# The negated mean of a layer norm: one VectorE reduction in place of a GpSimd product and a GpSimd subtraction

## The diff under test

VectorE writes minus the mean into `nm` with a reduction over an axis of one element, ahead of the reduction that adds epsilon to the variance, and signals it on a semaphore of its own. GpSimd waits for both, raises to the power, and multiplies `nm` in place; its subtraction from zero is gone.

```diff
+        s_mean = [sem(f"mean_negated_{u}") for u in range(6)]
...
                 r, shift = rs[:, u, t:t + tiles], nm[:, u, t:t + tiles]
+                pool.wait_ge(s_mean[u], n)
                 pool.wait_ge(s_var[u], n)
                 last = v.tensor_tensor(r, ve[:, u, t:t + tiles], mhalf[:, :].to_broadcast([P, tiles]), ALU.pow)
                 me.wait(me.did(last))
-                me.wait(me.did(v.tensor_tensor(shift, mv[:, u, t:t + tiles, 0], r, ALU.mult)))
-                last = v.tensor_tensor(shift, zero[:, :].to_broadcast([P, tiles]), shift, ALU.subtract)
-                last.then_inc(s_rstd[u], 1)
+                v.tensor_tensor(shift, shift, r, ALU.mult).then_inc(s_rstd[u], 1)
...
                 me.wait(me.did(last))
                 span = slice(t, t + len(tiles))
+                v.tensor_reduce(nm[:, u, span], mv[:, u, span, 0:1], AX_X, ALU.add, negate=True).then_inc(s_mean[u], 1)
                 v.tensor_reduce(ve[:, u, span], mv[:, u, span, 1:3], AX_X, ALU.add).then_inc(s_var[u], 1)
```

## What the kernel has to compute

```python
def _layernorm(x, axis=-1, eps=1e-05):
    m = jnp.mean(x, axis=axis, keepdims=True)
    v = jnp.var(x, axis=axis, keepdims=True)
    return (x - m) / jnp.sqrt(v + eps)
...
x = x + 0.5 * _L0_ffn_ref(_layernorm(x), ...)     # 128 -> 352 -> 128, operands quantised to FP4
x = x + _L0_attn_ref(_layernorm(x), ...)          # linear attention, 16 heads, and a feed-forward part
x = x + 0.5 * _L0_ffn_ref(_layernorm(x), ...)
x = x + 0.5 * _L1_ffn_ref(_layernorm(x), ...)     # 128 -> 512 -> 128
x = x + _L1_attn_ref(_layernorm(x), ...)          # causal softmax attention, 16 heads
x = x + 0.5 * _L1_ffn_ref(_layernorm(x), ...)
```

## The kernel as it stood

| | |
|---|---|
| three runs | 495.86, 516.27 and 517.2 us |
| the profiled execution's own time | 497.09 us |
| its span on the slowest core, core 3 | 495.4 us |
| spans of the eight cores | 485.7 to 495.4 us |
| busy on core 3: PE, DVE, ACT, POOL | 420.7, 344.8, 275.4, 278.1 us |
| instructions: PE, DVE, ACT, POOL | 3835, 867, 588, 571 |
| chain that ended last | PE 51%, DVE 19%, POOL 12%, ACT 6%, issue 5%, DMA 4% |

### Its profile

One profiled execution on the slowest core, in us unless ns is written; L12 is line 12 of the kernel. 1 busy time (PEld: TensorE's weight loads), 2 busy tenths in 40 slices (PEclk: granted clock), 3 DMA queues, 4 the chain that ended last, 5 costly groups with the idle time before them and its releaser, 6 DMA issues.

```text
span 495.4 us, 10683 instructions; the slowest of 8 cores (485.7 to 495.4 us)
## 1 busy us (share of the span) xinstructions
PE 420.7 (85%) x3835; PEld 305.2 (62%) x3835; DVE 344.8 (70%) x867; ACT 275.4 (56%) x588; POOL 278.1 (56%) x571
## 2 busy tenths in 40 slices
PE   0567899999999898799998998796897789888985
PEld 0235555555458787677876877574555456656874
DVE  6886578877437538598879888654675757999531
ACT  1363366555435376496957785766572644744542
POOL 2898656776100234659668789999767366212120
PEclk9995599999999999899999999999897969999997
DMA  8715200000000000000000000015143312400000
GB/s 185 201 22 111 27 0 1 1 0 2 0 0 1 2 0 1 3 0 2 1 0 2 2 15 1 1 18 96 18 86 63 54 19 51 66 3 4 5 3 11
DMA packets 25463, 13.33 MB, mean 27 GB/s; under 512 B 12378, under 2 KB 24642, under 8 KB 25412
## 3 DMA queue, kind: packets, MB, share of 16 engines
q1 hardware_dynamic: 24884, 12.29, 12.8%
q10 hardware_dynamic: 528, 0.36, 0.4%
HBM read 10.39 MB, written 2.11 MB: 25 GB/s over the span
## 4 chain that ended last, share of the span: by engine, by line
PE 51%; DVE 19%; POOL 12%; ACT 6%; issue 5%; DMA 4%; SPq 3%; ACTq 0%; POOLq 0%; DVEq 0%
PE psum L1691 5%; PE psum L1772 5%; PE psum L1825 5%; PE psum L1910 5%; DVE arena L1604 5%; PE psum L2073 4%; PE psum L1717 4%; PE psum L1756 4%; DMA arena<-scr_key_parts 3%; PE psum L1924 2%; POOL rs L903 2%; DVE arena L1482 2%; ACT arena L1174 2%; DVE arena L1626 2%; DVE arena L1525 2%
## 5 line engine op out<-in xcount | busy, mean ns | idle before, releaser
L903 POOL TENSOR_TENSOR rs<-ve,mhalf 128x2 f32<-128x2 f32 (+1 forms) x58 | 40.4, 697 | 72.0 <-DVE ve L1427 72.0
L1604 DVE TENSOR_REDUCE arena<-psum 128x2 f32<-128x1024 f32 x40 | 47.4, 1221 | 14.9 <-PE psum L2019 9.7
L1054 POOL TENSOR_SCALAR_AFFINE_SELECT arena<-arena 16x32 f32<-16x32 f32 x128 | 22.0, 203 | 52.3 <-ACT arena L1335 51.8
L1335 ACT ACTIVATE arena<-psum 128x832 f32<-128x832 f32 (+2 forms) x40 | 34.7, 894 | 27.6 <-PE psum L2051 27.6
L914 POOL TENSOR_TENSOR hv<-hv,hm 128x352 f32<-128x352 f32 x32 | 29.8, 951 | 30.9 <-ACT hm L1091 30.8
L1691 PE MATMUL psum<-WguT,xqT 128*128 128x352 f32 x128 | 45.7, 503 | 1.0 <-ACT xqT L1114 1.0
L2073 PE MATMUL psum<-arena 128*64 128x64 f32 (+7 forms) x1152 | 45.2, 233 | 1.3 <-DVE arena L1631 0.9
L2073 PEld LDWEIGHTS psum<-arena 128*64 128x64 f32 x1152 | 40.5, 143 | 5.8 <-issue 2.9
L1691 PEld LDWEIGHTS psum<-WguT,xqT 128*128 128x128 f32 x128 | 25.8, 210 | 15.4 <-issue 5.1
L1825 PE MATMUL psum<-arena 128*128 128x256 f32 x128 | 32.2, 387 | 0.9 <-DVE arena L1525 0.9
L1910 PE MATMUL psum<-arena 128*128 128x128 f32 x256 | 32.8, 287 | 0.0
(11 more groups left out here) (185 smaller groups left out, 1049.7 us busy)
## 6 DMA issues: line engine op xcount, KB each, us to landing
scr_key_parts<-arena SPq DMA_DIRECT2D x8, 192.0 KB, 2.8
arena<-scr_key_parts SPq DMA_DIRECT2D x8, 192.0 KB
arena<-scr_key_parts SPq DMA_DIRECT2D x8, 128.0 KB
X<-in_L_attn_src_dram SPq DMA_DIRECT2D x3, 256.0 KB, 5.7
arena<-in_c_key_rows_dram SPq DMA_DIRECT2D x8, 80.0 KB
arena<-in_L_attn_Wk_dram SPq DMA_DIRECT2D x1, 512.0 KB, 6.1
arena<-in_L_attn_Wq_dram SPq DMA_DIRECT2D x1, 512.0 KB, 6.9
arena<-in_L_attn_Wv_dram SPq DMA_DIRECT2D x1, 512.0 KB, 9.0
```

Of the source, the lines that this page charges most:

```text
L903: last = v.tensor_tensor(r, ve[:, u, t:t + tiles], mhalf[:, :].to_broadcast([P, tiles]), ALU.pow)
L1335: v.activation(pr[slot(n)][:, :, 0:w], both(("scores", n))[0][:, :, 0:w], ACT.Exp).then_inc(s_p, 1)
L1604: v.tensor_reduce(MXP[:, (HGROUPS * qd + g) % 2, :, m], both(("max", qd, g, m))[0], AX_X, ALU.max).then_inc(s_mxd, 1)
```

## Expected

The prediction gave TensorE half of the chain that ended last, VectorE 19%, GpSimd 12%. Fourteen norms at 0.15 us, 2.1 us, off the profiled execution's 497.1 us left 495.0 us, range 489 to 500 us.

## Measured

Change in run time: -0.77%.

| | before | after |
|---|---|---|
| median of 20 runs each | 511.04 us | 508.64 us |
| lowest and highest | 495.21, 520.74 us | 491.86, 534.79 us |
| ratio, after to before | | 0.9923, 95% interval 0.9894 to 0.9953 |
| instructions of DVE, POOL | 867, 571 | 925, 513 |

In 11 of the 20 executions of each kernel one or both dies had a lower granted clock and the time was 508 us or more, some 20 us longer; the medians contain these, the ratio is made from the other nine, the undisturbed ones (495.21 to 499.9 us before, 491.86 to 495.18 us after). Of 496 us the ratio is a gain of 3.8 us, with 2.3 to 5.3 us as its interval. The change is faster, by less than 2%. GpSimd has 58 instructions fewer, one for each norm: its product stays, now of `nm` instead of the mean, and only its subtraction is gone.

The account below looks back on a forecast made before the run.

Parts of the forecast that it names:

- the base: Starting time of the whole kernel: the profiled execution's 497.1 us, from which 2.1 us were taken to reach 495.0 us.
- The hand-over is 0.27 us shorter on GpSimd: In each norm, product to subtraction on GpSimd, with ScalarE starting behind it: the change takes away these 0.27 us.
- VectorE pays up to 0.16 us: In each norm, VectorE's added reduction ahead of the variance's costs at most about 0.16 us, less if the two overlap.
- Fourteen norms on the path, 2.1 us in sum: The power's 2% of the chain, about 10 us, means 14 of 58 norms, each gaining 0.15 us: 2.1 us.
- GpSimd's relief and VectorE's load were set equal: Off-path norms: GpSimd's 0.27 us shorter queue gains, VectorE's 0.16 us takes back; taken as equal.
- The strongest way to the other side: VectorE's chain share holds most added reductions, GpSimd's saving falls idle: 9 us more, 506 us; slower by over 2%, chance 0.04.

## Afterwards

### Why the prediction was wrong

The forecast was 495.0 us, 2.1 us less than before, with 489 to 500 us as the range; the measured median of 508.64 us lies outside it. The step that failed is the base: the 495.0 us were reckoned from the profiled execution's 497.1 us, although the table of before held two more runs at 516 and 517 us. The kernel has two groups of times, some 20 us apart (495 to 500 and 509 to 521 us before, 492 to 495 and 508 us or more after), and a range for the median had to reach over both. The direction, and the chance of 0.91 for a move within 2%, were right.

**The main cause of the gain.** The kernel became 3.8 us faster (ratio 0.9923, interval 0.9894 to 0.9953) because GpSimd has one instruction less in each norm. With that removal alone (which leaves out the minus sign), and no work added to VectorE, it took 491.85 us beside 496.31 us. At an equal granted clock the mean core gained 2.2 us (an estimate from the spans and clocks of all runs, standard error 0.2 us); with one subtraction put back into GpSimd's queue, behind the signal to ScalarE, 0.7 us were left. So the larger part of the 2.2 us is the length of GpSimd's queue: from 285 to 322 us GpSimd is busy for 33.2 of 37 us on core 3, and each norm that stands in its queue delays the quantised rows that TensorE needs. Four more such subtractions in each norm cost 28.9 us when they stand behind the norm's own signal, and 42.1 us when they stand ahead of it. What remains of the gain came with less time at the lower clock; that the shorter norm brings this is not shown, for the kernel with the subtraction put back had it too and took 0.9929 of before (interval 0.9888 to 0.9971).

**The hand-over is 0.27 us shorter on GpSimd.** Right: product and subtraction started 0.27 us apart, and GpSimd's queue moved forward by about that much at each norm. A bare norm gained 0.14 us from the start of VectorE's aggregate (mean and variance) to ScalarE's, close to the 0.15 us that the sum used.

**VectorE pays up to 0.16 us.** Too much: the two reductions start 0.07 us apart, though each lasts 0.15 us. In the change this part cost nothing that shows: TensorE's 1560th product (326 us) came 256.4 us after its 120th both with it and without it. The Trainium skill, page "VectorE: DVE Perf Modes", section "Two Vector instructions with no wait between them", has as a model that a Vector instruction waits for every earlier one to finish when it is held, as by an input or output that starts in another group of 32 partitions than the one before; here all start at partition 0, and the trace agrees (starts at 306.66 and 306.73 us).

**Fourteen norms on the path, 2.1 us in sum.** This term was mis-sized as well: 2.1 us were forecast, 3.8 measured, with the interval from 2.3 to 5.3 us. That it meets the 2.2 us at an equal clock is luck, since its way to them, 14 bare hand-overs, did not hold. The norms were counted by the power's share of the chain that ended last and priced as if each were a bare hand-over. That count says where a norm lies on the chain, not whether it lies there as a hand-over or as a piece of a full queue, and only in the second case can the whole 0.27 us be gained and VectorE's part be free. Seen from TensorE, the norms gave nothing up to 312 us, where 0.1 us of difference stands between the two kernels; in the 14 us behind it 0.8 us came (0.6 us against six of the eight cores of before), and a kernel with the change in the last 20 norms alone took the same 13.6 us there, one with it in the first 38 alone 14.2 us on six of its eight cores. At the start, where GpSimd is busy for 18.6 of the 20 us from 20 to 40 us, the full queue gave nothing that shows.

**GpSimd's relief and VectorE's load were set equal.** That step failed as well. The first is worth 1.5 of the 2.2 us at an equal clock, the second nothing that shows: with VectorE's reduction alone the time at an equal clock was 0.5 us less than before, not more. GpSimd's 92% of busy time from 300 to 350 us against VectorE's 62% (46.2 and 31.0 of 50 us) could have said so, had the shares been taken by stretch and not over the whole span.

**What the forecast left out: the clock.** Of the profiled gain, 2.3 us came between TensorE's products 1560 and 2160 (326 to 414 us), where the mean core spent 9.4 us at 1.2 GHz after the change and 14.5 us before. Over 44 cores of six kernels, a microsecond at the lower clock costs 0.49 us in this stretch (standard error 0.02; a straight line with a level for each kernel). The 5.1 us less of it are thus 2.5 us, the whole difference; at equal clock the two kernels do not differ there by more than 0.2 us. A kernel with nothing but VectorE's added reductions, which was 0.7 us late at product 1560, also had less of the low clock (11.5 us) and ended 2.0 us ahead in its profile. One profiled execution stands for each kernel, and over all runs the clock is worth less: the mean core spent 35.1 us at 1.2 GHz after the change and 37.8 us before, an estimated 1.0 us of its 3.2 us (489.7 to 486.5 us). So this part is real time, but it isn't shown that the shorter norm is what brings it, and why the drops were fewer is open. Where the rest of the 2.2 us at an equal clock comes, beyond the 0.9 us up to product 1560, one profile of each kernel can't tell.

**The strongest way to the other side**, 9 us slower through VectorE, did not come: with VectorE's part alone the ratio was 0.9967 (interval 0.9899 to 1.0035).

### What to carry to other kernels

Where an engine's queue has no idle time, an instruction costs its full pitch (start to start, here 0.27 us) for whatever stands behind it, even if its own result is early, until a wait for another engine takes part of it back; so price a removed instruction by stretch, with the busy share and the idle time of that engine there, and only then by the chain. When the effect of one instruction is as small as the scatter, run several more of it: four in each norm, once ahead of and once behind the signal, separated queue and hand-over, which the run with one could not by its time alone. Before giving a range, look at whether the listed times fall into one group or two.

### What the runs showed of the hardware that was not expected

The response to GpSimd's small instructions is not a straight line. One less gave 3.8 us, four more behind the signal cost 28.9 us, 7.2 us for each. With a longer queue TensorE waits for GpSimd in more places: 8 us are lost in the first 68 us, 21 us from 204 us on, where one less gained only from 312 us on. In the same stretches TensorE falls more often to the lower clock (20.5 us from product 120 to 1560, against 3.4 us).

TensorE's clock turned small shifts into scatter. On core 3 before, TensorE was busy for 2.40 of the 6 us ahead of 400 us, waiting for the key parts from memory, and the next 10 us ran at a granted clock of 0.51 (windows view; columns as above):

```profile
394.00:400.00 6.00, 2.40 (x58) 1.73 (x57) 2.54 (x7) 4.13 (x8) 4.95 (x21) 0.97 0.55 67
400.00:410.00 10.00, 10.00 (x119) 7.28 (x121) 5.77 (x10) 3.77 (x8) 5.40 (x27) 0.51 0.04 8
410.00:414.00 4.00, 3.93 (x79) 2.34 (x76) 2.11 (x2) 2.04 (x3) 2.68 (x17) 1.00 0.18 29
```

Before, the first of the two such loads took 6.70 us, with TensorE busy for 4.11 of them, and the next 7 us ran at 0.53. After, on the same core, it took 5.2 us, TensorE was busy for 4.04 of the 5.30 us around it, and no drop followed; a drop to 0.50 came only behind the second:

```profile
370.50:375.80 5.30, 4.04 (x28) 2.79 (x30) 1.49 (x6) 2.98 (x8) 5.30 (x8) 1.00 0.54 89
376.00:383.00 7.00, 6.04 (x60) 3.62 (x53) 6.51 (x18) 2.69 (x9) 5.91 (x13) 1.00 0.16 25
390.50:396.00 5.50, 3.15 (x61) 2.34 (x59) 2.62 (x9) 4.60 (x9) 4.38 (x18) 0.99 0.61 99
396.00:402.60 6.60, 5.11 (x62) 3.61 (x64) 2.85 (x5) 1.61 (x4) 3.26 (x15) 0.50 0.05 12
```

The Trainium skill, page "TensorE: Matmul & The Clock Gate", section "HAM oscillation — how this bites in real kernels", tells of a kernel in which each wait for a DMA is followed by matmuls at the throttled clock. The trace agrees in part: behind both loads of before and the second of after the clock fell, and the first of after shows that such a wait is not always followed by a drop.
